# One attention-and-feed-forward layer on one core: the first stage rewritten as slots of feed-forward work on float16 pairs

## The chip, the core and the metric

The kernel runs on one core of a Trainium2 chip. The metric is the device time of one execution in microseconds (us). The kernel before has a median of 1427.03 us over 3 runs (1425.35 to 1433.24). A profiled execution shows what TensorE (PE; its weight loads are PEld), VectorE (DVE), ScalarE (ACT), GpSimd (POOL), the DMA engines and the queue of SyncE (SP) did.

## What is computed

Input `x` is 2 x 1024 tokens of 512 numbers. It is normalized once; latent attention with 32 heads and a gated feed-forward layer both read the normalized rows, and both results are added to `x`.

```python
xn = _layernorm(x, axis=-1)
# attention
q = _rms_norm(x @ wq_a.T, q_norm_w) @ wq_b.T            # 192 latents, then 32 heads of 128 + 64
q_nope, q_pe = (q[..., :QK_NOPE], q[..., QK_NOPE:])
q_pe = _apply_rope(q_pe, cos[None, :, None, :], sin[None, :, None, :])
kv = x @ wkv_a.T                                        # 64 latents + 64 for the rotated key
k_pe = _apply_rope(k_pe, cos[None, :, :], sin[None, :, :])
kv_up = _rms_norm(kv_c, kv_norm_w) @ wkv_b.T
scores = (einsum(q_nope, k_nope) + einsum(q_pe, k_pe)) * scale     # causal, softmax
out = einsum(probs, v) @ wo.T
# feed-forward
x1, x2 = jnp.split(einsum('bsk,mk->bsm', x, w12) + b12, 2, axis=-1)
ffn = einsum('bsm,nm->bsn', silu(x1) * x2, w3) + b3
return x + attention(xn) + ffn(xn)
```

## The kernel before, in words

Precision is kept by pairs: a float32 number is written as a high part and a low part, and a product takes three matmuls (high by high, high by low, low by high). There are three stages. Each has one program per engine, in the order in which it is written; semaphores (`wait_ge`) join the engines, and at a stage's end all engines meet at a barrier.

**First stage, `dense`.** The 16 tiles of 128 tokens go through in four chunks of four. For a chunk, `layer_norm` (DVE) and `norm_root` (ACT) give normalized tiles `xn`; PE turns them (`turn_input`, 16 transposes), ACT rounds them to `xh` and DVE forms the rest `xl`. `latents` is 48 matmuls of 320 columns; ACT squares and copies the result to `lat`, DVE scales it to `qn` and `kn`, POOL rotates the 64 rotary numbers, PE turns all of it (`turn_latents`), ACT and DVE split it into `key_hi`, `key_lo`, `lat_hi`, `lat_lo`, which attention reads. The feed-forward work of a chunk is four times `up_gate`/`hidden` (24 matmuls of 512 columns each, `three`, L378 to L380), then four tiles of `down` (12 matmuls each). The pairs are of type `F32R`. PE's order in a chunk: four ups, with `turn_latents` after the second and third; the next chunk's `turn_input`; then, once DVE has set `hl_ready` for all four, the four downs; then the next chunk's `latents`. Weights are split by `split_weights` (ACT, then DVE) before the first chunk. POOL adds the bias `b3` to `x` in `y`, and SP stores the sums to a DRAM tensor `y`.

**Second stage, `attention`.** 32 windows (a pair of heads and one batch element) of 8 steps each. Ahead of the first step, PE, ACT, DVE and SP make the first pair's weights and its four query pieces, and two pieces of the next pair: `absorb(0)`, six `project`, `take`, `swap_halves`, the two rotary multiplications, `query_high` and the low parts. In the steps, PE computes `scores` of a long and a short row tile (`score_long`, `score_short`), DVE the row minimum, ACT the exponential, and so on. A query piece is half of the tokens for one head. Four pieces belong to a window: `PIECE` says at which steps of the windows ahead PE projects them and ACT takes them; POOL rotates the two pieces of a half together (loop over `k`): `swap_halves` issues four DMAs into `rot`, then come one product with `sinT`, two with `cosT`, two additions. Then ACT rounds a piece to `qh` (`query_high`, at the steps of `HIGH`), and POOL forms `ql` from it in `query_low(k - 1)`, which stands between the swap and the products of half `k`. PE starts a window only when the fourth `ql` of its pair is there (`ql_ready`, ahead of `scores` at step 0).

**Third stage, `combine`.** For each of the 16 tiles, SP loads and turns the attention output, PE multiplies it by the output weights (48 matmuls, L1015 to L1017), DVE adds the scaled sum to `y` (L1065), POOL stores the tile (L994) and, once that has landed (`stored`), loads `y` of the tile after next (L987).

## Time and profile before

| | us |
|---|---|
| median of 3 runs (lowest, highest) | 1427.03 (1425.35, 1433.24) |
| span of the profiled execution, first to last instruction | 1435.5 |
| start to the first feed-forward matmul | 37.35 |
| feed-forward chunks, to the end of the last matmul of the stage | to 226.80 |
| to the first score | to 255.63 |
| attention, to its end | to 1223.15 |
| combine | to 1435.5 |

| engine | PE | PEld | DVE | ACT | POOL |
|---|---|---|---|---|---|
| busy us (share of the span) | 1280.1 (89%) | 891.0 (62%) | 1033.0 (72%) | 950.3 (66%) | 772.0 (54%) |

The profiled execution shows no time of its own beside its span: 1435.5 us, 8.5 us above the median of the runs. A row of the instruction groups gives line, engine, operation, output and input, count, then busy us and mean ns of one, then the engine's idle time just before and who ended it. A wait row gives who waited for whom: us in total, times, longest.

### The profile page before, as it was taken

The page shows a single profiled execution, that of the slowest core. Times are in us where ns is not written, and L with a number is a line of the kernel's source. Part 1 is how long each engine was busy: PE and PEld are TensorE (multiplying, and loading weights), DVE is VectorE, ACT ScalarE, POOL GpSimd, SP SyncE. Part 2 cuts the span into 40 slices and gives each one's busy share as a digit, 9 for nine tenths or more (in the row PEclk, how much of TensorE's full clock was granted, in tenths as well). Part 3 has the DMA queues.
Part 4 walks back from the last instruction along what each step waited for, and adds up shares of the span by engine and source line. Part 5 has one row for each costly group of instructions (what it writes and reads, how often), then busy time and mean ns, then how long its engine had stood idle before and what let it go on. Part 6 is the DMA issues. An engine that isn't in the chain of part 4 may idle for free. (4 is left out here: it accounts for less than half of the span.)

```text
span 1435.5 us, 32537 instructions
## 1 busy us (share of the span) xinstructions
PE 1280.1 (89%) x12930; PEld 891.0 (62%) x12930; DVE 1033.0 (72%) x1648; ACT 950.3 (66%) x1658; POOL 772.0 (54%) x759
## 2 busy tenths in 40 slices
PE   3899996699989999999999999989999998589897
PEld 3787774466666666766666666666666665234343
DVE  3755643689888888989898988888899998522221
ACT  3544441688878778888887887878888886611120
POOL 0221020578777787787877777777788870001010
PEclk8999997799999999999999999999999999799999
DMA  5010104489979898999998989998999999899994
GB/s 166 31 59 30 52 8 146 76 141 193 173 145 175 145 190 157 173 173 155 191 175 152 174 162 180 174 150 168 157 178 169 158 166 159 197 201 243 209 244 93
DMA packets 566983, 218.48 MB, mean 152 GB/s; under 512 B 508721, under 2 KB 548273, under 8 KB 566193
## 3 DMA queue, kind: packets, MB, share of 16 engines
q1 hardware_dynamic: 556336, 191.75, 72.4%
q0 software_dynamic: 10496, 24.66, 7.1%
q8 instruction: 103, 1.69, 0.5%
q14 instruction: 48, 0.39, 0.1%
HBM read 48.57 MB, written 25.17 MB: 51 GB/s over the span
## 5 line engine op out<-in xcount | busy, mean ns | idle before, releaser
L855 DVE TENSOR_REDUCE shift_sb<-score_long 128x1 f32<-128x1024 f32 (+3 forms) x256 | 260.9, 1019 | 81.3 <-PE score_long L654 80.2
L861 DVE TENSOR_TENSOR prob_hl_sb<-prob_long_sb,prob_hl_sb 128x1024 f16<-128x1024 f32 (+3 forms) x256 | 319.3, 1247 | 0.0
L740 ACT ACTIVATE prob_long_sb<-score_long,shift_sb 128x1024 f32<-128x1024 f32 (+3 forms) x256 | 244.6, 955 | 31.4 <-DVE shift_sb L855 31.2
L748 ACT ACTIVATE prob_hl_sb<-prob_long_sb 128x1024 f16<-128x1024 f32 (+3 forms) x256 | 230.6, 901 | 0.1
L830 POOL TENSOR_TENSOR ql_sb<-qf_sb,qh_sb 128x512 f16<-128x512 f32 x124 | 145.6, 1175 | 150.4 <-ACT qh_sb L760 149.7
L651 PE MATMUL score_long<-key_hi,qh_sb 128*128 128x512 f16 (+3 forms) x512 | 177.5, 347 | 36.1 <-POOL ql_sb L830 26.5
L847 POOL TENSOR_TENSOR qf_sb<-qf_sb,rot_sb 64x512 f32<-64x512 f32 x124 | 188.8, 1522 | 9.5
L755 ACT ACTIVATE pth_short_sb<-flip 128x128 f16<-128x128 f32 (+3 forms) x256 | 111.7, 436 | 116.6 <-PE flip L664 115.7
L683 PE MATMUL acc<-ch,prob_t_sb 128*128 128x65 f16 x1664 | 177.5, 194 | 1.2 <-DMA prob_t_sb<-prob_hl_sb 1.2
L685 PE MATMUL acc<-ch,prob_t_sb 128*128 128x65 f16 x1664 | 177.8, 192 | 0.0
L684 PE MATMUL acc<-cl,prob_t_sb 128*128 128x64 f16 x1664 | 177.5, 191 | 0.0
L652 PE MATMUL score_long<-key_lo,qh_sb 128*128 128x512 f16 (+3 forms) x512 | 175.6, 343 | 0.0
L843 POOL TENSOR_TENSOR qf_sb<-qf_sb,cosT_sb 128x512 f32<-128x512 f32 x124 | 172.8, 1414 | 0.0
L653 PE MATMUL score_long<-key_hi,ql_sb 128*128 128x512 f16 (+3 forms) x512 | 172.2, 343 | 0.0
L823 POOL DMA_DIRECT2D rot_sb<-qf_sb x248 | 124.7, 508 | 68.2 <-DVE ql_sb L915 61.0
L683 PEld LDWEIGHTS acc<-ch,prob_t_sb 128*128 128x128 f16 x1664 | 152.5, 97 | 1.4 <-DMA prob_t_sb<-prob_hl_sb 1.4
L685 PEld LDWEIGHTS acc<-ch,prob_t_sb 128*128 128x128 f16 x1664 | 153.3, 97 | 0.0
L684 PEld LDWEIGHTS acc<-cl,prob_t_sb 128*128 128x128 f16 x1664 | 152.9, 98 | 0.0
L867 DVE TENSOR_TENSOR ptl_short_sb<-flip,pth_short_sb 128x128 f16<-128x128 f32 (+3 forms) x256 | 123.3, 481 | 18.3 <-ACT pth_short_sb L755 18.1
L740 ACT ACTIVATE prob_short_sb<-score_short,shift_sb 128x128 f32<-128x128 f32 (+3 forms) x256 | 134.4, 525 | 0.0
L855 DVE TENSOR_REDUCE shift_sb<-score_short 128x1 f32<-128x128 f32 (+3 forms) x256 | 122.5, 478 | 0.6 <-PE score_short L654 0.6
L651 PEld LDWEIGHTS score_long<-key_hi,qh_sb 128*128 128x128 f16 x512 | 50.0, 98 | 116.7 <-issue 33.6
(180 smaller groups left out, 3319.4 us busy)
## 6 DMA issues: line engine op xcount, KB each, us to landing
o<-o_sb SPq DMA_DIRECT2D x32, 512.0 KB, 4.6
o_nat_sb<-o SPq DMA_DIRECT2D x32, 512.0 KB, 7.0
rot_sb<-qf_sb POOLq DMA_DIRECT2D x248, 64.0 KB, 3.1
wo_sb<-wo SPq DMA_DIRECT2D x16, 512.0 KB, 4.7
wqk_sb<-wqk SPq DMA_DIRECT2D x16, 320.0 KB, 3.7
x_sb<-x SPq DMA_DIRECT2D x4, 1024.0 KB, 4.7
y<-y_sb SPq DMA_DIRECT2D x16, 256.0 KB, 2.0
prob_t_sb<-prob_hl_sb SPq DMA_TRANSPOSE x256, 4.8
```

What stands on the lines that cost most here:

```text
L651: nc.tensor.matmul(out, qh[:, row, q], key_hi[:, head, at], start=True, stop=False)
L652: nc.tensor.matmul(out, qh[:, row, q], key_lo[:, head, at], start=False, stop=False)
L653: nc.tensor.matmul(out, ql[:, row, q], key_hi[:, head, at], start=False, stop=not last)
L683: nc.tensor.matmul(acc[:, at:at + KVL + 1], hi, high, start=(j == 0), stop=False)
L684: nc.tensor.matmul(acc[:, at:at + KVL], hi, low, start=False, stop=False)
L685: mm = nc.tensor.matmul(acc[:, at:at + KVL + 1], lo, high, start=False, stop=(j == i))
L740: nc.scalar.activation(prob[kind][:, s % 2, 0:width(s, kind)], score_of(s, kind), ACT.Exp, bias=shift[:, s % (2 * WIN), kind:kind + 1], sc ...
L748: nc.scalar.activation(prob_hl[:, s % NHL, 0:n], prob[LONG][:, s % 2, 0:n], ACT.Copy).then_inc(hi_ready, 1)
L843: op = nc.gpsimd.tensor_tensor(qf[:, c, h, :], qf[:, c, h, :], cosT[:, h, at], ALU.mult)
L847: nc.gpsimd.tensor_tensor(qf[rows, c, h, :], qf[rows, c, h, :], rot[rows, c, :], ALU.add).then_inc(rot_add, 1)
L855: nc.vector.tensor_reduce(shift[:, s % (2 * WIN), kind:kind + 1], score_of(s, kind), AX.X, ALU.min).then_inc(shift_ready[kind], 1)
L861: nc.vector.tensor_tensor(prob_hl[:, s % NHL, n:2 * n], prob[LONG][:, s % 2, 0:n], prob_hl[:, s % NHL, 0:n], ALU.subtract).then_inc(lo_rea ...
```

## The change

In the first stage:

- The feed-forward and latent pairs become float16, with scales: the row norms of `w12` (a second copy `w12n` is loaded for them), of `w_lat` and of `w3` are measured on the chip (ACT `Square`, a PE matmul with ones, ACT `Sqrt`, DVE reciprocal) and the weights are scaled by them when they are split.
- The stage becomes 24 slots. A slot is one up (24 matmuls) or two downs (24 matmuls): four ups, then two slots of downs, for each chunk. The latent work is done in eight parts of two tiles: `latents(i)` in slot 2i+1, `turn_latents(i)` in slot 2i+2; `turn_input` of later parts stands in slots 2 to 12. All latents are inside the slots, those of the first chunk too. DVE and ACT run their share of a part in `after(s)`, ahead of the next slot's feed-forward work.
- The first pair's weights (slot 3) and the six projections (slots 7, 11, 15) move into the slots, on two PSUM banks of the stage; POOL rotates them (`rotate`) and forms `ql` between its latent parts. The tables, `qf`, `rot`, `qh`, `ql` and the first weights are held in `res` across both stages, and attention starts with step 0.
- `y` is preset with `x` by SP; `b3` is added in `combine` instead.

In attention: `HIGH` rounds both pieces of a half in one step (1 and 5) instead of two (1, 2, 5, 6). The query scales move from the tables into `take` (an operand per partition), the products with `cosT` cover 64 rows instead of 128, and POOL waits for its own results at two more places. In combine: POOL adds `b3` to a loaded `y` (`add_bias`) and waits for the load to do so.

```diff
+        PARTS = NT // 2
+        SLOTS = 6 * NCH
-        w12h, w12l = sb("w12h", [P, KH, 2 * FF], F32R), sb("w12l", [P, KH, 2 * FF], F32R)
+        w12h, w12l = sb("w12h", [P, KH, 2 * FF], F16), sb("w12l", [P, KH, 2 * FF], F16)
...
+        TURN_AT = {2: 2, 4: 3, 6: 4, 8: 5, 10: 6, 12: 7}
+        LATENT_AT = {2 * i + 1: i for i in range(PARTS)}
+        BACK_AT = {2 * i + 2: i for i in range(PARTS)}
+        PROJECT_AT = {7: (0, 1), 11: (2, 3), 15: (4, 5)}
+        HIGH_AT = {10: (0, 1), 16: (2, 3)}
+        ROOT_AT = {3: 2, 7: 3}
+        STATS_AT = {2: 2, 6: 3}
...
@@ SyncE
+            load_x(0)
+            sp.dma_start(ident[:], io["ident"]).then_inc(ident_in, 16)
+            load_stage(0, io["w12n"][:, 0:4, :], stage_in[0])
+            load_stage(1, io["w12n"][:, 4:8, :], stage_in[1])
+            load_stage(2, io["w12"][:, 0:2, :], stage_in[2])
+            load_stage(3, io["w12"][:, 2:4, :], stage_in[3])
...
@@ GpSimd
+            for i in range(4):
+                latents(i)
+            pool.wait_ge(t_in, 48)
+            rotate(0)
+            latents(4)
+            latents(5)
+            query_low(0)
+            latents(6)
+            rotate(1)
+            latents(7)
+            query_low(1)
...
@@ ScalarE
+            for s in range(SLOTS):
+                if up_at(s) is not None:
+                    up_gate(up_at(s))
+                if up_at(s - 1) is not None:
+                    hidden_hi(up_at(s - 1))
...
+                after(s)
+                if s == 3:
+                    act.wait_ge(absorb_mm, 1)
...
@@ VectorE
+            def after(s):
+                if s in LATENT_AT:
+                    latents(LATENT_AT[s])
+                if s in TURN_AT:
+                    input_lo(TURN_AT[s])
+                if s in BACK_AT:
+                    latents_lo(BACK_AT[s])
+                if s in STATS_AT:
+                    layer_norm(STATS_AT[s])
+                if s in ROOT_AT:
+                    normalize(ROOT_AT[s])
...
+            for s in range(SLOTS):
+                if up_at(s) is not None:
+                    hidden(up_at(s))
+                if up_at(s - 1) is not None:
+                    hidden_lo(up_at(s - 1))
...
@@ TensorE
+            def down(t):
+                n = t // TC
+                if t % TC == 0:
+                    pe.wait_ge(hl_ready, MT * (n + 1))
...
+            for s in range(SLOTS):
+                if up_at(s) is not None:
+                    up(up_at(s))
+                for t in down_at(s):
+                    down(t)
...
+                if s in TURN_AT:
...
+                    turn_input(TURN_AT[s])
+                if s in LATENT_AT:
+                    latents(LATENT_AT[s])
+                if s in BACK_AT:
+                    turn_latents(BACK_AT[s])
...
+                if s in PROJECT_AT:
...
+                    project(n)
+                    project(n + 1)
@@ attention
-        HIGH = {1: (0,), 2: (1,), 5: (2,), 6: (3,)}
+        HIGH = {1: (0, 1), 5: (2, 3)}
...
-                nc.scalar.activation(qf[:, n // 2 % 2, n % 2, :], out, ACT.Copy).then_inc(proj_out, 1)
+                nc.scalar.activation(qf[:, n // 2 % 2, n % 2, :], proj[:], ACT.Copy,
+                                     scale=q_scale[:, n % 2:n % 2 + 1]).then_inc(proj_out, 1)
...
+                pool.wait_ge(rot_add, 2 * k)
                 if k > 2:
                     query_low(k - 1)
-                    op = nc.gpsimd.tensor_tensor(qf[:, c, h, :], qf[:, c, h, :], cosT[:, h, at], ALU.mult)
+                    op = nc.gpsimd.tensor_tensor(qf[rows, c, h, :], qf[rows, c, h, :], cosT[rows, at], ALU.mult)
@@ combine
+            def add_bias(t):
+                pool.wait_ge(in_y[t % 2], loads(t))
+                nc.gpsimd.tensor_tensor(y[:, t % 2, :], y[:, t % 2, :], b3[:], ALU.add).then_inc(y_init, 1)
...
                 if t + 2 < NT:
                     load(t + 2)
+                    add_bias(t + 2)
...
-                dve.wait_ge(in_y[t % 2], loads(t))
+                dve.wait_ge(y_init, t + 1)
```

Three places show how instructions stand.

ACT before, from the third up of a chunk (the second chunk here) to its last rounding: `up_gate` is L192, `hidden_hi` L197, the next chunk's rounded inputs L174.

```order
L192 ACT_TABLE_LOAD
L192 ACTIVATE gate_sb<-bank,b_sb 128x512 [waits up_mm]
L197 ACTIVATE hh_sb<-hf_sb 128x512 [waits hf_ready]
L192 ACTIVATE gate_sb<-bank,b_sb 128x512 [waits up_mm]
L197 ACTIVATE hh_sb<-hf_sb 128x512 [waits hf_ready] x2
L174 ACTIVATE xh_sb<-bank 128x4x128 [waits xt_mm] x4
```

ACT now, from the chunk's fourth up in slot 3 to the last rounding in slot 4: `latents(1)` is L253 to L262, `norm_root(2)` L235, the first pair's weights L373 and L377, `hidden_hi(3)` L303.

```order
L298 ACTIVATE units_sb<-ffn2,b12_sb,up_scale_sb 128x512 [waits up_mm]
L303 ACTIVATE hh_sb<-units_sb,kap_sb 128x512 [waits hf_ready]
L253 ACTIVATE junk_t_sb,ss_sb<-latent0,lat_scale_sb 128x192 [waits lat_mm,rot_ready]
L255 ACTIVATE junk_t_sb,ss_sb<-latent0,lat_scale_sb 128x64
...
L261 ACT_TABLE_LOAD
L261 ACTIVATE rms_sb<-ss_sb,eps_sb 128x2 [waits ss_ready]
L262 ACTIVATE rms_sb<-ss_sb,eps_sb 128x2
L235 ACTIVATE sd_sb<-mv_sb,eps_sb 128x4 [waits mv_ready]
L373 ACTIVATE wf0_res<-turned0 128x2x2x64 [waits absorb_mm]
L377 ACTIVATE wh0_res<-wf0_res 128x512 [waits wlat_ready]
L303 ACTIVATE hh_sb<-units_sb,kap_sb 128x512 [waits hf_ready]
```

The last rounding of a chunk, which the downs need, stood right behind the one before it; now the part of latents and the weights stand between them.

ACT in attention before, steps 1 and 2 of a window: `query_high` is L760, `take` L765.

```order
L748 ACTIVATE prob_hl_sb<-prob_long_sb 128x896 [waits exp_long,turn_in1]
L760 ACTIVATE qh_sb<-qf_sb 128x512 [waits rot_add]
L755 ACTIVATE pth_short_sb<-flip 128x256 [waits flip_mm,pv_mm]
L740 ACTIVATE prob_long_sb<-score_long,shift_sb 128x768 [waits lo_ready,shift_long]
L740 ACTIVATE prob_short_sb<-score_short,shift_sb 128x384 [waits flip_mm,shift_short]
L748 ACTIVATE prob_hl_sb<-prob_long_sb 128x768 [waits exp_long,turn_in2]
L765 ACTIVATE qf_sb<-proj 128x512 [waits proj_mm,ql_ready]
L760 ACTIVATE qh_sb<-qf_sb 128x512 [waits rot_add]
```

ACT in attention now, the same two steps: `query_high` is L959, `take` L964.

```order
L947 ACTIVATE prob_hl_sb<-prob_long_sb 128x896 [waits exp_long,turn_in1]
L959 ACTIVATE qh_res<-qf_res 128x512 [waits rot_add] x2
L954 ACTIVATE pth_short_sb<-flip 128x256 [waits flip_mm,pv_mm]
L939 ACTIVATE prob_long_sb<-score_long,shift_sb 128x768 [waits lo_ready,shift_long]
L939 ACTIVATE prob_short_sb<-score_short,shift_sb 128x384 [waits flip_mm,shift_short]
L947 ACTIVATE prob_hl_sb<-prob_long_sb 128x768 [waits exp_long,turn_in2]
L964 ACTIVATE qf_res<-proj,q_scale_res 128x512 [waits proj_mm,ql_ready]
```

The second rounding stands one step earlier; the same holds at steps 5 and 6.

POOL in combine before, from the first tiles on: the stores are L994, the loads L987.

```order
L987 DMA y_in_sb<-y 128x512 x2
L994 DMA out<-y_in_sb 128x512 [waits sum_ready]
L987 DMA y_in_sb<-y 128x512 [waits out_stored]
L994 DMA out<-y_in_sb 128x512 [waits sum_ready]
L987 DMA y_in_sb<-y 128x512 [waits out_stored]
```

POOL in combine now: the stores are L1159, the loads L1144, the additions L1149.

```order
L1149 TENSOR_TENSOR y_in_sb<-y_in_sb,b_sb 128x512 [waits sum_in1]
L1159 DMA out<-y_in_sb 128x512 [waits sum_ready]
L1144 DMA y_in_sb<-kept_y 128x512 [waits out_stored]
L1149 TENSOR_TENSOR y_in_sb<-y_in_sb,b_sb 128x512 [waits sum_in0]
L1159 DMA out<-y_in_sb 128x512 [waits sum_ready]
```

Behind each load there now stands an addition that waits for it, and the next tile's store stands behind that.

## Rows read from the trace of the kernel before

**Rows 1.** Busy time by stage: PE, PEld, DVE, ACT, POOL, granted clock, DMA.

```profile
37.35:226.80 189.45, 175.95 (x834) 145.43 (x832) 105.27 (x233) 89.90 (x234) 32.41 (x40) 0.96 0.11 38
226.80:255.63 28.83, 11.37 (x38) 9.01 (x39) 12.73 (x21) 7.02 (x12) 0.00 (x0) 0.70 0.48 155
255.63:1223.15 967.52, 901.76 (x11226) 645.37 (x11226) 841.42 (x1295) 789.62 (x1333) 721.74 (x682) 0.99 0.92 164
```

**Rows 2.** Around the first stage's end, instructions in order of time.

```profile
229.93 0.33 SPq L551 DMA_DIRECT2D wqk_sb<-wqk  x1
...
255.63 0.58 PE L651 MATMUL score_long<-key_hi,qh_sb 128*128 128x512 f16 x1 [9.05 <-DVE ql_sb L915]
```

**Rows 3.** PE in order of time: two of F32R, eight transposes, two of float16.

```profile
37.35 0.39 PE L378 MATMUL bank<-xh_sb,w12h_sb 128*128 128x512 f32 x1
...
48.31 0.40 PE L380 MATMUL bank<-xh_sb,w12l_sb 128*128 128x512 f32 x1
...
160.37 1.04 PE L389 MATMUL bank<-ident_sb,xn_sb 128*128 128x128 f32 x8
...
1242.83 0.38 PE L1016 MATMUL sum<-wol_sb,oT_sb 128*128 128x512 f16 x1
...
1244.98 0.38 PE L1017 MATMUL sum<-woh_sb,oT_sb 128*128 128x512 f16 x1
```

**Rows 4.** Head of the kernel: DMA rate in one us, then DVE and ACT.

```profile
236.00:237.00 1.00, 0.00 (x0) 0.00 (x0) 0.57 (x1) 0.40 (x1) 0.00 (x0) 0.50 1.03 385
...
8.62 2.46 DVE L281 BATCH_NORM_STATS2 st_sb<-x_sb 128x6 f32<-128x512 f32 x4
...
20.02 1.06 ACT L165 ACTIVATE w12h_sb<-y_sb 128x1024 fp32r<-128x1024 f32 x1
```

**Rows 5.** PE's longest wait for hidden values, and the stretch right behind it.

```profile
PE bank L378 <- DVE hl_sb L329: 3.0, 1, 3.0
...
214.00:220.00 6.00, 6.00 (x20) 4.76 (x20) 2.52 (x7) 2.49 (x9) 0.00 (x0) 0.72 0.00 0
```

**Rows 6.** Side work of the stage: groups, two stretches, and one DVE row.

```profile
L186 ACT ACT_TABLE_LOAD x3 | 3.8, 1283 | 0.1
L186 ACT ACTIVATE rms_sb<-ss_sb,eps_sb 128x4 f32<-128x4 f32 x4 | 1.2, 299 | 0.0
L329 DVE TENSOR_TENSOR hl_sb<-hf_sb,hh_sb 128x512 fp32r<-128x512 f32 x16 | 11.0, 687 | 0.5
...
29.93:31.71 1.78, 0.70 (x3) 0.73 (x4) 1.23 (x1) 1.78 (x11) 0.00 (x0) 0.50 0.72 242
195.38:196.82 1.44, 1.44 (x8) 1.16 (x7) 1.44 (x9) 0.00 (x0) 0.00 (x0) 1.00 0.00 0
...
13.42 1.92 DVE L290 TENSOR_SCALAR xn_sb<-x_sb,mv_sb,rsd_sb 128x512 f32<-128x512 f32 x4
```

**Rows 7.** Waits from 300 to 1200 us that hold PE.

```profile
PE score_long L651 <- POOL ql_sb L830: 26.2, 26, 2.7
PE score_short L651 <- ACT prob_short_sb L740: 22.4, 64, 1.1
```

**Rows 8.** POOL in order of time: the second low part of a half.

```profile
637.23 1.16 POOL L830 TENSOR_TENSOR ql_sb<-qf_sb,qh_sb 128x512 f16<-128x512 f32 x1 [2.03 <-ACT qh_sb L760]
```

**Rows 9.** Combine: POOL's waits and stores, its loads, the bias addition, the last sum.

```profile
POOL y_in_sb L987 <- DMA out<-y_in_sb: 68.7, 14, 7.0
...
y_in_sb<-y POOLq DMA_DIRECT2D x14, 256.0 KB, 6.1
...
L157 POOL TENSOR_TENSOR y_sb<-x_sb,b_sb 128x512 f32<-128x512 f32 x16 | 20.2, 1294 | 0.0
...
1255.10 8.40 DMA y_in_sb<-y
...
1279.24 0.54 POOL L994 DMA_DIRECT2D out<-y_in_sb  x1 [10.15 <-DVE y_in_sb L1065]
...
1428.71 0.75 DVE L1065 SCALAR_TENSOR_TENSOR y_in_sb<-sum,scale_sb,y_in_sb 128x512 f32<-128x512 f32 x1 [9.61 <-PE sum L1017]
```

More of the change, by code:

```diff
@@ L29 @@
 O_SPAN, W_SPAN = 4096.0, 32768.0
+X_SPAN, H_SPAN = 1024.0, 32768.0
 ds = bass.ds
@@ L372, in _ @@
+            dve.wait_ge(t_in, 48)
+            nc.vector.tensor_copy(ident_b[:], ident[:])
+            nc.vector.tensor_copy(mask_b[:], mask[:])
         @block.tensor
         def _(pe):
[L374 to L381 removed]
@@ L440, in _ @@
-            pe.wait_ge(y_out, 16)
-            turn_input(0)
-            pe.wait_ge(w_lo, NP_LAT)
-            latents(0, None)
-            for n in range(NCH - 1):
-                chunk(n, True)
-            chunk(NCH - 1, False)
+                        pe.wait_ge(qkl_ready, t - 1)
+                    cols = slice(t % TC * P, (t % TC + 1) * P)
+                    out = sums[t % 2][:, 0:LAT]
+                    for k in range(KH):
+                        hi, lo = xh[:, n % 2, k, cols], xl[:, n % 2, k, cols]
+                        nc.tensor.matmul(out, hi, wlh[:, k, :], start=(k == 0), stop=False)
+                        nc.tensor.matmul(out, hi, wll[:, k, :], start=False, stop=False)
+                        mm = nc.tensor.matmul(out, lo, wlh[:, k, :], start=False, stop=(k == KH - 1))
```

951 lines of the change are left out of this document (530 added, 421 removed).

## The prediction

> **What bounds the kernel now.** I read the busy time by stage first. In the feed-forward chunks PE is busy 175.95 of 189.45 us while DVE, ACT and POOL have room; in the 28.83 us behind them PE works 11.37 us, and no engine is busy half of the time: this is a chain of small steps, not work. In attention PE is busy 901.76 of 967.52 us [rows 1]. So the first stage has three kinds of time to give back: the head up to 37.35 us, PE's own work, and the bare stretch to the first score at 255.63 [rows 2, 3]. In attention only PE's waits can give time. The wait view names two that matter: 26.2 us in 26 waits at a window's start for the low part of the last query piece, and 22.4 us in 64 waits for the short exponential [rows 7]. In combine PE sets the pace too, but POOL's chain of store, load and (now) addition has a pace of its own, which I read from its waits [rows 9].
>
> **First stage: the head.** Before the first feed-forward matmul there now are: `x`, 2 MiB of `w12n`, 2 MiB of `w12`. At the 385 GB/s that the DMA engines reach [rows 4], some 5.3 MB are there after 1.5 + 13.8 = 15.3 us. ACT's work ends later: `x` at 5.5 (my estimate from the same rate), 2.5 for the statistics [rows 4], 2.1 for their end, a table load and a root [rows 6], so 10.1; eight squares of 512 columns at 0.65 (half of the 1.06 for 1024 columns [rows 4], and its accumulator), 5.2; four roundings of inputs at 0.6, 2.4; root, reciprocal, bound and root, 2.0; two high parts of 2048 columns, 4.2, so 24.0. DVE's low part of the second half is 2.5 behind, and may overlap the first half. I count slot 0 from 26.9 us; PE does a quarter of it before that, which I set against a slow clock there. That is 10.4 us ahead of 37.35, though the first latents no longer come first.
>
> **First stage: PE's work.** F32R matmuls of 512 columns start (48.31 - 37.35) / 47 = 0.233 us apart, float16 ones (1244.98 - 1242.83) / 10 = 0.215 [rows 3]. 576 of them in 24 slots are 123.8 us (before 134.3). 192 latents of 320 columns at 320/512 of 0.215 are 25.8; 112 transposes in 14 groups of 8 at 1.04 [rows 3] 14.6; six projections, still F32R, 30 x 0.233 = 7.0, and 1.0 for the absorbed weights. Sum 172.2.
>
> **First stage: new waits.** The downs of a chunk wait for `hl_ready` of its fourth up. Before, that cost 3.0 us where nothing stood between, and behind it the granted clock was 0.72 over 6 us, 1.7 us lost [rows 5]. Now ACT and DVE do `latents(i)` between the fourth up and its last rounding; their own input comes from PE's latents behind that up. From the last latent matmul: ACT 0.9 (half of the 1.78 for two tiles), a table load 1.28 and two roots 0.5 [rows 6], 2.7; DVE's reciprocal, scaling (bounded above by the 1.44 of two tiles [rows 6]) and float16 parts, 2.2; `hidden_lo` 0.7 [rows 6]. This is 5.6 us of idle PE in slot 10. In slot 4 `normalize(2)` (1.92 [rows 6] and a reciprocal) and the low weights (0.7) stand in the same line on DVE, less 0.7 for PE's absorb: 7.7. In slot 16 two projections cover 2.3: 3.3. In slot 22 no part stands there: 3.0. Sum 19.6, and four times 1.7 for the clock 6.8: 26.4. `turn_latents` waits for the same chain and POOL's two copies, about 5.2 us against a slot of 24 x 0.215 = 5.2: nothing. POOL's `rotate` (some 11 us) stands ahead of `latents(4)` and `latents(7)`, whose results PE wants about 21 us after it can start: nothing.
>
> On the table load the row shows 1283 ns, with 0.1 us idle ahead of it in three of them and none ahead of the root behind it [rows 6]. The Trainium skill (ScalarE: Activation LUTs, What ACT_TABLE_LOAD costs) adds a drain of about 1.38 us to each switch, which no row here shows; by it three of the four chains would be 1.4 longer, and the forecast 4 us later.
>
> So the last down ends at 26.9 + 172.2 + 26.4 = 225.5 us: where it ended before (226.80). The slots by themselves gain nothing; what they take in is the preamble. The barrier and SP's first issue stood 3.1 us behind that end [rows 1, 2]; with the first pair ready the first score comes at about 228.6 instead of 255.63. **Gain 27.0 us.** Bounds: with half of the waits 13 more; with each of the eight parts 2 us late and its clock 1.7 more, 30 less.
>
> **Attention.** Both roundings of a half now run at step 5. The second low part on POOL waited 2.03 us for its rounding [rows 8]; now it follows the first, some 2 us earlier. A window starts after a wait of 26.2 / 26 = 1.0 us at the mean, 2.7 at most [rows 7]. Taken 2 us earlier, a wait of the mean vanishes and the longest keeps 0.7; if as much of the 26.2 as possible sat in waits of 2.7, that would be 9.7 waits and 6.5 us left. So 20 to 26 us go, if nothing takes their place. I take 21, near the lower end: the extra rounding puts ACT's next exponential some 0.6 us later at steps 2 and 6, and PE already waits for short exponentials [rows 7]. The price of the operand in `take`, of POOL's two waits on itself (under 0.1 us each) and of 64 rows instead of 128 lies on engines that have room [rows 1]: nothing. **Gain 21 us**, bounds 0 and 26.
>
> **Combine.** POOL's loop for a tile was store and wait, 68.7 / 14 + 0.55 = 5.45 us, then a load that it didn't wait for. Now it waits: 6.1 to landing, and 1.29 for the addition [rows 9], with 0.3 for semaphores 13.2 us. PE needs 48 x 0.215 = 10.3 us per tile, so the loop is slower than PE and saturates once two tiles of slack are used up. From the store at 1279.24 twelve loops go to the addition that the last sum needs: 1279.24 + 12 x 13.2 = 1437.6, against 1428.71 for that sum [rows 9]. **Loss 9 us.** Bounds: nothing with loops under 12.4; with the longest store (7.0 + 0.55) and load (8.40) of these rows 12 x 17.6, a loss of 62.
>
> **Sum.** -27 - 21 + 9 = -39 us on the profiled span, 1435.5 to 1396.5. The span lies 8.5 us above the median of the runs; I carry the difference over one to one: 1427 - 39 = 1388 us.
>
> **The rivals.**
>
> *The parts come late in every slot.* If the chain of squares, table load, roots, scaling and copies is 7 us instead of 5.2, PE waits in every even slot and the clock falls each time: 8 x (2 + 1.7) = 30, which eats the gain of the stage. 1427 - 39 + 30 = 1418. For it: the chain is as long as the slot by my own count, and it passes through ACT, DVE and POOL. Against: only at 4 of 8 places PE has nothing else queued.
>
> *The window's wait moves.* PE waits as long for the short exponential as it did for `ql`, because ACT has the second rounding in a step that it was already late in; or `ql` stays late because the rotary DMAs land late. No gain in attention: 1427 - 27 + 9 = 1409. For it: 64 waits for that exponential already. Against: they are 22.4 / 64 = 0.35 us long at the mean, and ACT is busy 82% in this stage [rows 1].
>
> *Slower: POOL's loop in combine.* Its place is the wait for the load ahead of the next store; its price 12 x (loop - 12.4) us. It eats the other 48 us from a loop of 16.4 us on. With 17.6 the time is 1427 - 48 + 62 = 1441. For it: the DMA engines are full there, and the loads have taken 8.40 us. Against: that is the longest of them, and a slower loop thins the traffic.
>
> **How the numbers follow.** Forecast 0.60 (its own range 1374 to 1402, from the bounds of stage waits and loop length); parts late 0.14; wait moves 0.20; slower 0.06. The range 1369 to 1414 leaves out the slower case, most of the late parts, and a twentieth below. Faster by over 0.5% (7 us, about what a measurement of this kernel can tell from no change) holds for the first three cases but for their overlaps (two together, 1439, or a long loop with either): faster 0.87, same 0.06, slower 0.07.
>
> **What would show it.** Right: the first score near 228.6 in the changed trace; the last down near 225, with idle PE ahead of the downs in slots 4, 10, 16, 22 of about 8, 6, 3 and 3 us; PE's wait for `ql` at window starts under 5 us in all; stores in combine some 13 us apart in its second half, DVE's last sums waiting for POOL and not for PE. Wrong: waits of PE for `turn_latents` in even slots, waits for the short exponential grown by what `ql` lost, or stores still following PE's sums.

## The result, and the profile after

The changed kernel takes 1389.15 us (median of four runs, 1379.91 to 1395.80), the kernel before beside it 1426.19 us (1421.68 to 1433.24): a ratio of 0.973, 95% interval 0.9683 to 0.9777. That is 37 us less where 39 were forecast. Three terms make the forecast, and one of them had the wrong sign, so the stages come first.

The profiled execution of the changed kernel has a span of 1384.4 us. Its busy time by stage, with the columns of [rows 1] (start and end, length, busy time of PE, PEld, DVE, ACT and POOL, granted clock, DMA share, GB/s):

```profile
32.13:224.91 192.78, 172.60 (x896) 92.65 (x895) 95.57 (x222) 92.59 (x238) 41.35 (x86) 0.95 0.16 51
224.91:228.55 3.64, 0.37 (x2) 0.03 (x1) 1.02 (x3) 0.00 (x0) 0.00 (x0) 1.00 0.23 84
228.55:1180.30 951.75, 896.38 (x11226) 640.41 (x11226) 882.31 (x1295) 802.95 (x1333) 747.42 (x682) 0.99 0.92 168
1180.30:1384.40 204.10, 171.29 (x770) 75.64 (x770) 61.99 (x67) 51.90 (x52) 39.70 (x50) 0.93 0.97 207
```

The 28.83 us of [rows 1] between the first stage and the first score are 3.64 us now. The first score starts at 228.55 (before 255.63 [rows 2], so 27.1 us earlier), the attention stage is 15.8 us shorter (967.52), and the combine stage takes 204.1 us where it took 1435.5 - 1223.15 = 212.35, so 8.2 us less. These sum to the 51.1 us between the two spans; why the medians differ by 37 only, the repeated traces below tell.

**First stage.** TensorE's waits up to 258 us (total, times, longest) hold the four gaps that the forecast named in one line; beside it the stage has waits of more than 4 us only in the head (11.2 and 7.6; one of 5.2 us lies in attention's first window):

```profile
PE ffn L632 <- DVE hl_sb L472: 20.1, 4, 7.6
```

The longest one in order of time, on TensorE, ScalarE and VectorE, in slot 3 and at the start of slot 4:

```profile
57.17 1.28 ACT L261 ACT_TABLE_LOAD   x1
58.46 0.30 ACT L261 ACTIVATE rms_sb<-ss_sb,eps_sb 128x2 f32<-128x2 f32 x1
...
59.97 0.71 ACT L303 ACTIVATE hh_sb<-units_sb,kap_sb 128x512 f16<-128x512 f32 x1
...
61.27 1.91 DVE L405 TENSOR_SCALAR x_sb<-x_sb,mv_sb,rsd_sb 128x512 f32<-128x512 f32 x4
63.10 0.69 DVE L553 TENSOR_TENSOR wl_res<-wf_res,wh_res 128x512 fp32r<-128x512 f32 x1
63.70 0.75 DVE L472 SCALAR_TENSOR_TENSOR hl_sb<-units_sb,kap_sb,hh_sb 128x512 f16<-128x512 f32 x1
64.50 0.61 PE L632 MATMUL ffn<-w3h_sb,hh_sb 128*128 128x512 f16 x1 [7.57 <-DVE hl_sb L472]
64.91 0.63 PE L633 MATMUL ffn<-w3l_sb,hh_sb 128*128 128x512 f16 x1
```

`hl` of the fourth up (L472) needs 1.5 us of work, but stands on both engines behind the latents' table load, roots and scaling, then behind the normalisation of a later chunk and the low weights. The two matmuls after the wait start 0.41 us apart where they start 0.215 apart at full clock [rows 3]: the wait also costs clock. The granted clock in the 6 us behind each of the four waits:

```profile
64.50:70.50 6.00, 6.00 (x17) 2.19 (x18) 0.71 (x1) 0.00 (x0) 0.00 (x0) 0.58 0.01 3
121.41:127.41 6.00, 6.00 (x22) 2.50 (x23) 0.75 (x1) 0.00 (x0) 0.00 (x0) 0.77 0.04 15
176.61:182.61 6.00, 6.00 (x16) 2.18 (x17) 0.66 (x1) 0.00 (x0) 0.00 (x0) 0.53 0.00 0
214.75:220.75 6.00, 6.00 (x28) 2.74 (x29) 1.36 (x2) 0.00 (x0) 0.00 (x0) 1.00 0.12 44
```

**Attention.** From 270 to 1170 us one large wait of TensorE is left. The wait for `ql` of [rows 7] (26.2 us, 26 times) has no row any more; the wait for the short exponential was 22.4 us, 64 times:

```profile
PE score_short L865 <- ACT prob_short_sb L939: 37.1, 80, 1.7
```

Thirteen of these waits are 1.2 us or longer and make 16.7 us; in the trace of before none reached 1.2.

**Combine.** GpSimd's waits from 1180 us on, and the transfers of the stage (times issued, KB, median us to landing):

```profile
POOL y_in_sb L1149 <- DMA y_in_sb<-kept_y: 69.7, 15, 8.9
POOL y_in_sb L1144 <- DMA out<-y_in_sb: 65.1, 14, 6.5
...
POOL out L1159 <- DVE y_in_sb L1231: 24.3, 2, 15.7
...
y_in_sb<-kept_y POOLq DMA_DIRECT2D x16, 256.0 KB, 5.1
out<-y_in_sb POOLq DMA_DIRECT2D x16, 256.0 KB, 4.3
oT_sb<-o_hl_sb SPq DMA_TRANSPOSE x32, 6.3
...
1377.58 0.75 DVE L1231 SCALAR_TENSOR_TENSOR y_in_sb<-sum,scale_sb,y_in_sb 128x512 f32<-128x512 f32 x1 [9.61 <-PE sum L1183]
```

Only two stores of 16 still wait for VectorE's sum: the loop of store, load and add is serial, as foreseen. But a round takes (1369.74 - 1209.27) / 14 = 11.46 us and not 13.2, and the last sum waits for TensorE's product, with the same 9.61 us as in [rows 9].

### The profile page after: what moved, and what is told of

Read it like the earlier page. It is cut to its first block and busy times, and to the rows that moved or that the text cites. A ratio compares the mean times of both kernels' runs of the same rounds, so it can differ in the third digit from the quotient of the medians.

```text
span 1384.4 us, 32687 instructions
## 1 busy us (share of the span) xinstructions
PE 1252.6 (90%) x12936; PEld 815.6 (59%) x12936; DVE 1058.0 (76%) x1641; ACT 966.1 (70%) x1663; POOL 828.9 (60%) x823
## 3 DMA queue, kind: packets, MB, share of 16 engines
q8 instruction: 103, 1.69, 0.5%
## 5 line engine op out<-in xcount | busy, mean ns | idle before, releaser
L1028 POOL TENSOR_TENSOR qf_res<-qf_res,cosT_res 64x512 f32<-64x512 f32 x124 | 191.0, 1540 | 8.5
L1032 POOL TENSOR_TENSOR qf_res<-qf_res,rot_res 64x512 f32<-64x512 f32 x124 | 184.3, 1486 | 9.5
L865 PE MATMUL score_long<-key_hi_res,qh_res 128*128 128x512 f16 (+3 forms) x512 | 176.1, 344 | 3.7 <-PEq L47 3.3
L897 PE MATMUL acc<-ch_res,prob_t_sb 128*128 128x65 f16 x1664 | 177.6, 194 | 0.9 <-DMA prob_t_sb<-prob_hl_sb 0.9
L899 PE MATMUL acc<-ch_res,prob_t_sb 128*128 128x65 f16 x1664 | 178.0, 193 | 0.0
L898 PE MATMUL acc<-cl_res,prob_t_sb 128*128 128x64 f16 x1664 | 177.7, 191 | 0.0
L1014 POOL TENSOR_TENSOR ql_res<-qf_res,qh_res 128x512 f16<-128x512 f32 x124 | 141.5, 1162 | 58.9 <-ACT qh_res L959 58.7
L866 PE MATMUL score_long<-key_lo_res,qh_res 128*128 128x512 f16 (+3 forms) x512 | 174.1, 340 | 0.0
L867 PE MATMUL score_long<-key_hi_res,ql_res 128*128 128x512 f16 (+3 forms) x512 | 170.6, 340 | 0.0
L899 PEld LDWEIGHTS acc<-ch_res,prob_t_sb 128*128 128x128 f16 x1664 | 153.4, 97 | 0.0
L897 PEld LDWEIGHTS acc<-ch_res,prob_t_sb 128*128 128x128 f16 x1664 | 152.5, 97 | 1.1 <-DMA prob_t_sb<-prob_hl_sb 1.1
L898 PEld LDWEIGHTS acc<-cl_res,prob_t_sb 128*128 128x128 f16 x1664 | 152.9, 98 | 0.0
```

What stands on the lines that cost most here:

```text
L865: nc.tensor.matmul(out, qh[:, row, q], key_hi[:, head, at], start=True, stop=False)
L866: nc.tensor.matmul(out, qh[:, row, q], key_lo[:, head, at], start=False, stop=False)
L867: nc.tensor.matmul(out, ql[:, row, q], key_hi[:, head, at], start=False, stop=not last)
L897: nc.tensor.matmul(acc[:, at:at + KVL + 1], hi, high, start=(j == 0), stop=False)
L898: nc.tensor.matmul(acc[:, at:at + KVL], hi, low, start=False, stop=False)
L899: mm = nc.tensor.matmul(acc[:, at:at + KVL + 1], lo, high, start=False, stop=(j == i))
```

## The experiments

Fourteen traces, cut at the first score and at the start of the combine stage (us; the last column is the median of the timed runs, and in brackets that of the kernel before on the same chip):

| kernel | first score | attention | combine | span | runs |
|---|---|---|---|---|---|
| before | 255.6 | 967.6 | 212.3 | 1435.5 | 1426.2 |
| e1 before again | 255.5 | 955.7 | 208.1 | 1419.3 | 1421.1, one run (1435.0) |
| e2 before, rounded together | 252.6 | 949.7 | 209.9 | 1412.2 | 1415.2 (1435.0) |
| after | 228.6 | 951.7 | 204.1 | 1384.4 | 1389.2 (1426.2) |
| e3 after, rounded apart | 232.2 | 975.5 | 203.4 | 1411.1 | 1414.7 (1435.0) |
| e4 hidden first | 208.8 | 955.1 | 198.6 | 1362.5 | 1368.1 (1435.0) |
| e5 no cosine products | 232.0 | 949.4 | 199.3 | 1380.7 | 1382.6, one run (1427.4) |
| e6 no bias | 232.2 | 954.5 | 213.2 | 1399.9 | 1393.0 (1427.4) |
| e7 three adds | 231.2 | 952.1 | 221.4 | 1404.7 | 1406.5 (1427.4) |
| e8 after again | 232.0 | 954.1 | 197.6 | 1383.7 | 1386.4 (1427.4) |
| e9 wait only | 230.5 | 956.5 | 202.1 | 1389.1 | 1390.7 (1423.2) |
| e10 weights later | 231.0 | 959.7 | 204.3 | 1395.0 | 1394.1 (1423.2) |
| e11 both | 208.2 | 958.3 | 198.6 | 1365.1 | 1367.9 (1423.2) |
| e12 narrow subtractions | 231.0 | 955.1 | 201.2 | 1387.3 | 1388.7 (1431.9) |

### Both kernels again

> The kernel before once more, for a second trace of it: what of the 51.1 us between the two spans (1435.5 and 1384.4) is the change, and what is one execution against another. The traces put the 51.1 us at 27.1 in the first stage, 15.8 in the attention and 8.2 in the combine stage, while the medians differ by 37 us. If the combine stage's 8.2 us are scatter, this trace has the first score at 255.6 +- 1, an attention stage of 967.5 +- 3, and a combine stage of 204 to 208 us instead of 212.35. If the new combine loop itself is faster, this trace has 212 +- 1 again.

Measured: 1421.08 us, with an attention stage 11.9 us and a combine stage 4.2 us shorter than in the first trace of before. The expectation looked for scatter in the combine stage alone; most of it lies in attention, where TensorE's waits for `ql` were 9.5 us shorter in this execution (from 270 to 1140 us, against 25.6 us in the first trace of before):

```profile
PE score_long L651 <- POOL ql_sb L830: 16.1, 21, 2.7
```

So the 15.8 us of the two first traces are not the attention stage's price; the execution of before that was profiled first is a long one (its span alone is over the longest of the runs beside it).

> The changed kernel again, on the chip of these runs, to stand beside e5 to e7, and for a second trace of it. By the traces so far: first score at 228.5 to 232 (the first matmul started at 24.7 us in one execution and at 26.9 in two others of the same head), attention stage 952 +- 4, combine stage 204 +- 3; ratio 0.968 to 0.978.

Measured: 1386.38 us (1385.61 to 1387.62), ratio 0.9703, interval 0.9663 to 0.9743. Two stages as expected, the combine stage with 197.6 us lies 3.4 under the range given. The head differs between executions: the first up started at 24.66 us in the first trace of after and at 26.4 to 27.1 in the eight other traces with the same first stage, whose first score comes at 230.5 to 232.2.

### Attention: the line that rounds the pieces together

```
-        HIGH = {1: (0,), 2: (1,), 5: (2,), 6: (3,)}
+        HIGH = {1: (0, 1), 5: (2, 3)}
```

> The kernel before with one line of the change alone: both query pieces of a half are rounded in the same step. Theory 1: the whole gain of the attention stage belongs to this line, 16 us (ratio about 0.989, some 1411 us); TensorE's waits for ql (26.2 us) go, about 15 us come back as waits for the short exponential, and VectorE's low part of 896 columns, which then runs beside two subtractions of GpSimd in a row instead of one, rises from 1117 ns to about 1.9 us. Theory 2: the gain comes from the other edits of the query path (the sine and cosine tables without q_scale, the products of 64 rows, the projection's waits). Then this kernel gains less than 5 us and the low part stays at 1.1 us.

Measured: 1415.2 us, ratio 0.9865 with 0.9804 to 0.9925, 20 us (11 to 28). TensorE's waits from 270 to 1150 us (before: 25.6 for `ql`, 19.6 for the short exponential), then VectorE's low part by shape (busy time, mean ns; before: 1119):

```profile
PE score_short L651 <- ACT prob_short_sb L740: 33.8, 73, 1.6
...
PE score_long L651 <- POOL ql_sb L830: 0.3, 1, 0.3
...
L861 DVE TENSOR_TENSOR prob_hl_sb<-prob_long_sb,prob_hl_sb 128x896 f16<-128x896 f32 x59 | 109.9, 1862 | 0.0
```

All three as theory 1 has it. The line alone, in the old kernel, takes the wait for `ql` away, lets the waits for the short exponential grow by 14 us and makes the 896-column low part 0.75 us longer.

> The changed kernel with that line undone: the two pieces of a half are rounded in steps 1 and 2, 5 and 6 as before. Theory 1: the attention stage is 967 us again, 16 longer, TensorE waits for ql about 26 times and 26 us, the low part of 896 columns is back at 1.1 us, and the time is about 1405 us (ratio 0.985). Theory 2: the stage stays at 952 us and the time at 1389. The first stage is untouched: first score at 228.5 +- 0.5.

Measured: 1414.74 us, ratio 0.9856 (0.9805 to 0.9906), 10 us over the expected time, with an attention stage of 975.5 us (waits from 270 to 1150 us):

```profile
PE score_long L865 <- POOL ql_res L1014: 33.0, 30, 2.7
PE score_short L865 <- ACT prob_short_sb L939: 17.6, 60, 0.7
...
L1046 DVE TENSOR_TENSOR prob_hl_sb<-prob_long_sb,prob_hl_sb 128x896 f16<-128x896 f32 x58 | 65.2, 1123 | 0.0
```

The direction is theory 1's, the size larger than said, and the first score was 232.2, not 228.5. With the pieces apart the three traces have 967.6, 955.7 and 975.5 us, with the pieces together and nothing else moved in the stage seven have 949.7 to 956.5. The line is the stage's whole gain, 13 us between these means and 20 in the timed runs of e2.

### Attention: where the rest of the gain went

> The changed kernel without GpSimd's two products with the cosine table in each half of a window (the queries of the attention stage lack that factor). Theory 1: VectorE's low part is long because it and GpSimd's operations hold each other up; with 2 of 7 GpSimd operations gone the low part of 768 columns falls from 1.54 us to 1.0 to 1.2, VectorE's busy time in the stage falls by 20 us or more, and TensorE's waits for the short exponential fall from 37 us to 15 to 25, so the attention stage shrinks from 952 to some 935 to 942 us. Theory 2: these waits come from ScalarE, which now rounds two query pieces in one step (1.15 us ahead of the next exponential); then the waits stay at 33 us or more and the stage at 948 or more, whatever the low part does.

```
-                pool.wait_ge(rot_mul, 2 * k + 1)
-                for h, rows in ((0, slice(KVL, P)), (1, slice(0, ROPE))):
-                    op = nc.gpsimd.tensor_tensor(qf[rows, c, h, :], qf[rows, c, h, :], cosT[rows, at], ALU.mult)
-                op.then_inc(rot_mul, 1)
-                pool.wait_ge(rot_mul, 2 * k + 2)
+                pool.wait_ge(rot_mul, k + 3)
```

Measured: GpSimd is 175 us less busy (568.82 against 743.87 us from 235 to 1150 in e8), and next to nothing follows: 949.4 us, waits for the short exponential of 34.8 us (e8: 34.0), a low part of 768 columns of 1543 ns (e8: 1507). Theory 1 fails in the form given: the products taken out are not the operations that stand beside VectorE at the long wait, as the next rows show. Theory 2's sign (waits over 33 us) is there, so the trace of e8 was read at one of the long waits, in step 6 of a window; GpSimd, VectorE, ScalarE and TensorE:

```profile
649.79 2.28 POOL L1014 TENSOR_TENSOR ql_res<-qf_res,qh_res 128x512 f16<-128x512 f32 x2 [1.50 <-ACT qh_res L959]
652.03 2.12 POOL L1025 TENSOR_TENSOR rot_res<-rot_res,sinT_res 128x512 f32<-128x512 f32 x1
...
651.32 1.69 DVE L1046 TENSOR_TENSOR prob_hl_sb<-prob_long_sb,prob_hl_sb 128x896 f16<-128x896 f32 x1
652.94 1.76 DVE L1057 TENSOR_TENSOR wl_res<-wf_res,wh_res 128x512 fp32r<-128x512 f32 x1
...
655.47 0.79 ACT L939 ACTIVATE prob_long_sb<-score_long,shift_sb 128x640 f32<-128x640 f32 x1 [1.40 <-DVE shift_sb L1040]
...
656.89 0.23 PE L865 MATMUL score_short<-key_hi_res,qh_res 128*128 128x128 f16 x1 [1.25 <-ACT prob_short_sb L939]
```

TensorE waits for an exponential, that for a shift, and the shift stands on VectorE behind two operations that take 3.4 us together. Beside an idle GpSimd they take 1.08 and 0.68. Once in two windows the low part of the next pair's weights (L1057) falls into this step; its mean is 754 ns in the trace of before and 1604 ns in e8. VectorE's two operations stand beside GpSimd's second subtraction and its sine product, which e5 kept.

> The changed kernel with the rounding of the next pair's absorbed weights (0.62 us on ScalarE, its low part on VectorE a step later) in step 7 of a window in place of step 5, so that VectorE's part falls into step 0 and no longer right behind the 896-column low part of step 6. In the trace that part took 1.76 us there beside GpSimd, ScalarE then waited 1.40 us for the shift and TensorE 1.25 us for the short exponential, once in two windows. Theory 1 (VectorE's queue behind two operations that GpSimd slows is what gives the gain of the rounding back): the waits of 1.25 us go, the waits for the short exponential fall from 34 to 37 us to 16 to 20, and the attention stage from 952 to 955 to 934 to 940 us; time some 15 us below the changed kernel's (ratio about 0.960). Theory 2 (ScalarE's two roundings in step 5 are the cause, so a new place moves the wait): the waits stay over 30 us and the stage over 948.

```
-  high_weights_at = lambda s: s % WIN == (3 if s < WIN else 5)
+  high_weights_at = lambda s: s % WIN == (3 if s < WIN else 7)
...
-                if s < STEPS and s > 0 and high_weights_at(s - 1) and new_pair(w) is not None:
-                    weights_low(new_pair(w))
+                if s < STEPS and s > 0 and high_weights_at(s - 1) and new_pair((s - 1) // WIN) is not None:
+                    weights_low(new_pair((s - 1) // WIN))
```

Measured: 1394.05 us, ratio 0.9796 (0.976 to 0.9833), no gain and rather a loss (attention 959.7, waits of 40.4 us). The wait moved along with the operation, VectorE, GpSimd, ScalarE and TensorE in the new place:

```profile
598.53 1.76 DVE L1057 TENSOR_TENSOR wq_l_sb<-wq_f_sb,wq_h_sb 128x512 fp32r<-128x512 f32 x1
...
596.62 3.12 POOL L1032 TENSOR_TENSOR qf_res<-qf_res,rot_res 64x512 f32<-64x512 f32 x2
...
601.33 1.01 ACT L939 ACTIVATE prob_long_sb<-score_long,shift_sb 128x896 f32<-128x896 f32 x1 [1.69 <-DVE shift_sb L1040]
...
602.76 0.34 PE L865 MATMUL score_short<-key_hi_res,qh_res 128*128 128x384 f16 x1 [1.93 <-ACT prob_short_sb L939]
```

The operation takes 1.76 us again, now beside GpSimd's adds. That the waits stay over 30 us is what theory 2 said; that ScalarE's two roundings are their cause is not, since here ScalarE itself waits 1.69 us for the shift, in a step without a query's rounding.

> The changed kernel with GpSimd's subtractions for the low parts of the queries cut from 512 to 64 columns from the third window on (the other columns of these low parts are those of an earlier window). What is open: e10_weights_later moved TensorE's long wait along with VectorE's low part of the weights (1.25 us at step 6's end became 1.93 us two steps on), and that operation took 1.76 us in both places, beside the subtractions in one and beside GpSimd's adds in the other, where it takes 0.68 us with GpSimd idle; e5_no_cos freed GpSimd of its products and the low parts stayed as long. Theory 1: VectorE is held up by whatever two-operand operation GpSimd runs beside it. Then with the subtractions cut (1.16 us each to some 0.2) the 896-column low part falls from 1.92 us to 1.1 to 1.4, the weights' part in step 6 from 1.76 to 0.7 to 1.1, TensorE's waits for the short exponential from 34 us to 16 to 24, and the attention stage from 954 to 936 to 946. Theory 2: GpSimd has nothing to do with it; then the 896-column part stays at 1.8 or more and the waits over 32 us.

```
-                    nc.gpsimd.tensor_tensor(ql[:, 2 * (p % 2) + h, at], qf[:, c, h, :], qh[:, 2 * (p % 2) + h, at],
+                    wide = 512 if p < 2 else 64
+                    at = slice(c * 512, c * 512 + wide)
+                    nc.gpsimd.tensor_tensor(ql[:, 2 * (p % 2) + h, at], qf[:, c, h, 0:wide], qh[:, 2 * (p % 2) + h, at],
                                             ALU.subtract).then_inc(ql_ready, 1)
```

Measured: the low part of 896 columns falls to 1183 ns, but the time is 1388.7 us, the stage 955.1 and the waits 34.8 us, all as in the changed kernel. VectorE's group by shape; then VectorE and GpSimd in one of the two windows (of 14) where GpSimd's next product came late:

```profile
L1048 DVE TENSOR_TENSOR prob_hl_sb<-prob_long_sb,prob_hl_sb 128x896 f16<-128x896 f32 x59 | 69.8, 1183 | 0.0
...
L1059 DVE TENSOR_TENSOR wq_l_sb<-wq_f_sb,wq_h_sb 128x512 fp32r<-128x512 f32 x7 | 11.4, 1622 | 0.0
...
708.07 1.08 DVE L1048 TENSOR_TENSOR prob_hl_sb<-prob_long_sb,prob_hl_sb 128x896 f16<-128x896 f32 x1
709.07 0.79 DVE L1059 TENSOR_TENSOR wq_l_sb<-wq_f_sb,wq_h_sb 128x512 fp32r<-128x512 f32 x1
...
712.39 1.28 POOL L1027 TENSOR_TENSOR rot_res<-rot_res,sinT_res 128x512 f32<-128x512 f32 x1 [2.38 <-DMA rot_res<-qf_res]
```

What theory 1 says of single operations is shown: with the subtractions nearly gone the 896-column part is back at its length, and the weights' part takes 0.79 us beside a subtraction of 64 columns (0.68 in the other such window, at 1003.04, with GpSimd idle), with no wait of TensorE behind either. In the other twelve windows the products come earlier, stand beside the weights' part, and that keeps its 1.76 us. TensorE's wait at this place follows the length of VectorE's two low parts together: 1.69 and 1.76 us give 1.25 (e8, above), 3.25 and 0.68 give 1.72 (first trace of after, last section), 1.08 and 1.77 give 0.64 (here, at 415.77). So the fourteen windows wait 11.1 us here and 16.9 in e8. What theory 1 says of the stage fails all the same: the waits at other places grew by as much. The low part of 640 columns is longer in this run (1125 ns against 937 in e8); that this is the reason is not shown.

### Combine: the add and the wait

> The changed kernel without the bias b3: no add on GpSimd in the combine stage, and VectorE's sum waits for the load of y as before (b3 is missing in the result). Theory 1 (the prediction's): the add makes GpSimd's loop the pace of the stage and costs 9 us; without it the combine stage is 195 +- 3 us. Theory 2: the loop is hidden behind TensorE and the transfers of o; the stage stays at 204 +- 3 and the time within 0.4% of the changed kernel's. Theory 3: the loop that waits for its own load spreads the transfers and helps; then the stage is back at 208 to 212.

```
-            pool.dma_start(b3[:], io["b3"].broadcast_to([P, H])).then_inc(b3_in, 16)
-            pool.wait_ge(b3_in, 16)
-            add_bias(0)
-            add_bias(1)
-                    add_bias(t + 2)
...
-                dve.wait_ge(y_init, t + 1)
+                dve.wait_ge(in_y[t % 2], loads(t))
```

Measured: 1393.01 us (1388.01 to 1401.74), all four runs above all four of e8 on the same chip (1385.61 to 1387.62), so without the add the kernel is slower by 6.6 us. The combine stage of the profiled run, the longest of the four, is 213.2 us. Theory 3 holds by the trace; by the runs, 0.48% over e8, the kernel is just past the 0.4% that theory 2 allows. The transposes of `o` that TensorE's products wait for land later without the add; e6, then e8, from some 40 us into the stage on (times issued, median us to landing):

```profile
oT_sb<-o_hl_sb SPq DMA_TRANSPOSE x27, 8.1
...
oT_sb<-o_hl_sb SPq DMA_TRANSPOSE x27, 6.0
```

> The changed kernel without the bias add (b3 is missing in the result), but GpSimd still waits in every round of the combine stage until its own load of y has landed, before it looks at the next store. So far the stage took 197.6 to 204.1 us in five traces with the add, and 208.1 to 213.2 in four without it (e6 among them). Theory 1: it is the wait that helps: the store of a tile and the load of the next but one go one behind the other and a tile later, off TensorE's beat, so that the transposes land in some 6.0 to 6.6 us and not in 7.6 to 8.1. Then this kernel has 197 to 205 us, stores that follow loads, and a time within 0.4% of the changed kernel's. Theory 2: it is the 1.3 us of the add that shifts the beat. Then it has 208 or more, like e6.

```
                 if t + 2 < NT:
                     load(t + 2)
+                    pool.wait_ge(in_y[t % 2], loads(t + 2))
```

(this on top of the edit of e6.) Measured: a combine stage of 202.1 us, 12 of 16 stores behind a load (row below) and 4 behind a sum, transposes in 6.8 us over the whole stage (7.7 in e6, 5.8 in e8); 1390.65 us, ratio 0.9778 (0.9744 to 0.9812). GpSimd's wait:

```profile
POOL out L1155 <- DMA y_in_sb<-kept_y: 56.2, 12, 9.9
```

By the trace theory 1: the wait alone gives most of what the add gave. The times don't show it: e6 and e9 ran on other chips, and their ratios to the kernel before on the same chip are 0.9755 and 0.9778.

> The changed kernel with b3 added, subtracted and added again: GpSimd's loop of the combine stage is 2.6 us or a little more longer, 11.46 + 2.6 = 14.1 us a tile, above TensorE's pace of 11.3. If the loop is serial as the prediction has it (store, its landing, load, its landing, add), VectorE's sums now wait for GpSimd, the stores stand 14 us apart, and the stage grows by 14 x 2.6 = 37 us at most, 25 to 37 with the slack of the start, to a time of 1415 to 1425. If the loop has slack that the trace doesn't show, it grows by under 10 us.

```
-                nc.gpsimd.tensor_tensor(y[:, t % 2, :], y[:, t % 2, :], b3[:], ALU.add).then_inc(y_init, 1)
+                for i, op in enumerate((ALU.add, ALU.subtract, ALU.add)):
+                    if i:
+                        pool.wait_ge(y_init, 3 * t + i)
+                    nc.gpsimd.tensor_tensor(y[:, t % 2, :], y[:, t % 2, :], b3[:], op).then_inc(y_init, 1)
```

Measured: 1406.53 us, 20.1 over e8; a stage of 221.4 us. Most of VectorE's sums no longer wait for TensorE ("issue" is time in which they waited for nothing that the profile names; a tenth sum is put down to GpSimd's add, and the nine look like it):

```profile
  issue: 89.2, 9
  PE sum L1186: 43.0, 5
```

The serial loop is real and does become the bound. But stores stand (1399.3 - 1213.9) / 15 = 12.4 us apart and not 14.1: at the slower pace stores and loads land in 3.5 and 4.2 us (medians of the stage) where they took 4.7 and 4.4 in e8 and 4.3 and 5.1 in the first trace of after. The price is 20 us where 25 to 37 were expected.

### Past the changed kernel

> The changed kernel, with the last hidden quarter of a chunk (its rounding on ScalarE, its low part on VectorE) taken out of the slot behind and put ahead of the latents' work in its own slot. Theory: the waits of 7.57, 5.80 and 3.46 us ahead of the downs of chunks 0 to 2 stand only in the order of these two queues; they fall under 0.5 us each, TensorE has no pause there and no slow clock behind it (0.42 instead of 0.21 us for a matmul), so the first score comes 17 to 22 us earlier, at 207 to 212, with the wait of the last chunk left (3.3 us); time about 1369 us (ratio 0.960). Rival: the latents' work that is now 1.5 us later is what the rotations and the turned latents wait for; then new waits of turn_latents of 1 us and more in each of 7 slots, and a gain under 10 us.

The edit on ScalarE; VectorE's with `hidden_lo` is the same:

```
-                if up_at(s - 1) is not None:
+                if up_at(s - 1) is not None and s % 6 != MT:
                     hidden_hi(up_at(s - 1))
+                if s % 6 == MT - 1:
+                    hidden_hi(up_at(s))
...
                 after(s)
```

Measured: 1368.13 us (1363.92 to 1371.86), ratio 0.954 (0.9477 to 0.9602). TensorE's waits up to 258 us, and the stretch from the first up to the first score here and in the changed kernel:

```profile
PE ffn L636 <- DVE hl_sb L474: 3.5, 2, 3.3
...
26.80:208.80 182.00, 175.15 (x922) 94.70 (x922) 103.40 (x247) 97.55 (x252) 41.49 (x86) 0.99 0.20 67
...
24.66:228.55 203.89, 180.44 (x922) 95.89 (x923) 102.97 (x247) 97.83 (x252) 41.35 (x86) 0.95 0.19 63
```

The theory holds in all its numbers: 16.6 us of waits and 5.3 us of busy time at a lower clock go, 21.9 us in all, and no new wait for the latents appears. The 7.57, 5.80 and 3.46 us were an order in two queues and nothing else.

> Both edits that pointed past the changed kernel: the last hidden quarter ahead of the latents (e4_hidden_first) and the pair's weights in step 7 (e10_weights_later). They lie in different stages, so they should add: first score at 207 to 210 us (or 2 us earlier where the first matmul starts at 24.7), attention 934 to 940, combine 197 to 204; time 1347 to 1356 us, ratio 0.940 to 0.950.

Measured: 1367.93 us (1361.64 to 1371.30), ratio 0.9612 (0.9578 to 0.9646). First score and combine as expected, attention 958.3 us as e10's, so the second edit adds nothing. The version that beats both kernels is e4_hidden_first.

## Why the prediction was right, and where it was not

**Head and first stage (-27).** The first score at 228.6 was met to 0.1 us, the end of the last down (225.5) to 0.2. The terms: slot 0 counted from 26.9 to 32.1 us; it ran from 24.66 to 32.13, so the allowance for the quarter done earlier was right in its sum. The four gaps were forecast as 7.7, 5.6, 3.3 and 3.0 us and measured 7.57, 5.80, 3.46 and 3.27. The clock behind them was forecast as 6.8 us; by the granted clock of the four stretches above it is 6 x (0.42 + 0.23 + 0.47 + 0.00) = 6.7, in three places instead of four. That the first score was met so closely is luck: the other traces have it 2 to 3.7 us later, and the gain is rather 23 us against the three first scores of before (252.6 to 255.6) than 27; the head's transfers vary, which the sum had as one value.

The drain that the Trainium skill (ScalarE: Activation LUTs, What ACT_TABLE_LOAD costs) adds, about 1.38 us for each load of 1283 ns, is not in this trace either: the load at 57.17 starts 0.02 us after the instruction ahead of it ends, and the root follows at 58.46. The forecast without it was the right one.

**Rival: parts late in every slot.** It did not happen: in the changed kernel's trace `turn_latents` (its weight load) waited once, for 0.6 us.

**Attention (-21).** The mechanism was right, and e2 and e3 show that this line alone carries the stage. The wait for `ql` went as a whole (26 us; the forecast kept up to 6). What was too small was the price on the other side: 5 us were set aside for waits for the short exponential, and 14 to 15 came (37.1 against 22.4 in the changed kernel, 33.8 against 19.6 in e2). The second rival was half right by this. Its reason was wrong: not ScalarE's two roundings in one step, but VectorE, whose two low parts stand beside GpSimd's subtractions and sine product; the thirteen long waits (16.7 us) end behind them. The forecast had counted the new order on GpSimd as free, since that engine has room [rows 1]; it never asked what runs on VectorE at that moment. In timed runs the line is worth 11 to 28 us, which holds the 21.

**Combine (+9).** The wrong term, in its sign. The step that failed is "12 x 13.2": the loop was summed from the landings of the trace of before, 5.45 for a store and 6.1 for a load. In the new order they are 5.2 and 5.1 us, and no run shows the 0.3 us for semaphores: with the addition of 1.26 us these make 11.56, and a round takes 11.46 at the mean, under the 12.4 that the forecast itself gave as the threshold. Of its two signs of a right reading, stores 13 us apart and last sums waiting for GpSimd, neither is there. That a loss of nothing was one end of the bounds, and a gain was left out, is the real fault: the chain of store, load and add also moves the traffic of `y` off TensorE's beat, and the stage got shorter. Eight traces with the add and nothing else in that stage changed have 197.6 to 204.3 us (mean 200.9), four without add or wait 208.1 to 213.2 (mean 210.9). So -10 by the traces (-6.6 by the runs of e6 and e8) and not +9, a miss of 16 to 19 us, which made up for what attention and the first stage gave less and for the long execution of before. That the sum lies within 2 us of the measured gain is luck. Why a serial loop lets the transposes land a microsecond or two earlier is argued (fewer transfers under way at once, e9), not shown.

**Rival: slower.** Its mechanism exists, as e7 shows, but a slower loop also thins the traffic, as the forecast's own sentence against it said: 2.6 us of added work make a round of 12.4 us.

**From span to median.** The 8.5 us by which the first trace lies above its median were carried over one to one. e1 shows what they were: 16 us of attention and combine that another execution doesn't have. The gain against e1's span is 35 us, against the first trace 51, and the runs say 37 and 41.

## What to carry to other kernels

Where work for another stage is put into slots, the slot's own last step must stand ahead of it in every queue it shares; here the order of two calls on two engines was worth 22 us, about as much as the whole move gave (23). A stage whose transfers are full can gain from a wait, and landings measured in the old order are bounds and no price for a new one. Before two operations are put side by side on VectorE and GpSimd, ask what each of them reads.

## What the runs showed of the hardware

VectorE's low parts, which read two operands in SBUF, are held up by GpSimd's tensor operations while those run, and hold GpSimd up in turn. At one place of the changed kernel's first trace VectorE and GpSimd started in the same moment (VectorE, GpSimd, then TensorE's wait behind them):

```profile
703.36 3.25 DVE L1046 TENSOR_TENSOR prob_hl_sb<-prob_long_sb,prob_hl_sb 128x896 f16<-128x896 f32 x1
706.53 0.68 DVE L1057 TENSOR_TENSOR wq_l_sb<-wq_f_sb,wq_h_sb 128x512 fp32r<-128x512 f32 x1
...
703.36 2.29 POOL L1014 TENSOR_TENSOR ql_res<-qf_res,qh_res 128x512 f16<-128x512 f32 x2
707.30 1.26 POOL L1025 TENSOR_TENSOR rot_res<-rot_res,sinT_res 128x512 f32<-128x512 f32 x1 [1.65 <-DMA rot_res<-qf_res]
...
709.41 0.23 PE L865 MATMUL score_short<-key_hi_res,qh_res 128*128 128x128 f16 x1 [1.72 <-ACT prob_short_sb L939]
```

The low part ended 0.96 us after the second of GpSimd's two subtractions, which is nearly its own 1.08 us: here it got its turn after both. With GpSimd idle from 705.65 the next operation took 0.68. Among the parts of 896 columns this is the only such start in the trace. Nearly all others wait for the second subtraction alone, as in the rows of e8 under e5: the low part at 651.32 ended 0.94 us after that subtraction, and ahead of the sine product queued behind it, which took 2.12 us where it takes 1.26 at 707.30. The Trainium skill (SBUF — State Buffer, SBUF: two separate sides) says that the two engines share a pair of ports under an exclusive lock, also where VectorE has two SBUF inputs and GpSimd reads SBUF, and that the later one is blocked for the whole instruction of the other. These traces agree; in the rows above the wait lasted through two instructions in a row.

The other surprise is the scatter: one kernel's attention stage was 967.6 us in one execution and 955.7 in another, with the same first score, most of it in the waits for `ql` (25.6 and 16.1 us).
